# Second layer norm and first two feed-forward chunks drawn into the last attention block; zero points unpacked once

## Chip, cores and metric

One NeuronCore of a Trainium2 chip runs the whole program. The metric is the device time of one launch in microseconds (us). Before the change three runs took 1104.23, 1104.41 and 1106.26 us, with a median of 1104.41 us. In what follows PE is TensorE, ACT ScalarE, DVE VectorE, POOL GpSimd, and SP the engine whose queue issues most transfers (DMAs).

## What is computed

One transformer block over 1024 tokens of width 512 with adaptive layer norm: six modulation vectors come from one conditioning vector, attention runs over 32 query heads and 8 key heads, and the feed-forward part has 4-bit weights.

```python
mod = (_silu(L0_c) @ L0_wmod).reshape(1, 6, 1, -1)
sa, ca, ga, sb, cb, gb = (mod[:, i] for i in range(6))
h = layernorm(x) * (1 + ca) + sa
x = x + clamp(ga) * attention(h)          # causal, bias -slope * sqrt(distance)
h = layernorm(x) * (1 + cb) + sb
# weights: w[k, n] = (q[k, n] - (z[g, n] + 1)) * s[g, n], g = k // 128, 8 nibbles in an int32
gate, up = h @ Wg, h @ Wu                  # 512 -> 1376
x = x + clamp(gb) * ((gate * sigmoid(gate) * up) @ Wd).astype(float16)
```

## The kernel before

Every product that must be exact is made of three passes over a number split into a high and a low part (`h_hi`, `h_lo` and so on): `products` (lines 1304 to 1310) issues high by high, high by low and low by high.

**Attention.** The outer loop runs over 4 pairs of key heads. Within a pair there are 16 units: `n` 0 to 7 are the eight tiles of 128 tokens for head A, 8 to 15 those for head B, each with four query heads `g`; `i = n % 8` is the tile, so a unit with a larger `i` has longer rows. In unit `n` PE makes the scores of unit `n+1`, then the output product of unit `n-1` (`output_product`, lines 1419 to 1429), then the weighted sum of values of unit `n` (`attend`, lines 1400 to 1416). The softmax of unit `n+1` goes in between through DVE (`bias_and_minimum`, `invert`, `weights_lo`), ACT (`exponential`, `weights_hi`) and, for the last head of each unit, POOL (`last_head`, lines 603 to 612). SP then turns each head's weights by a transposing DMA (`turn`, line 466) into the tile that `attend` reads. DVE's `out_lo` (line 1101) makes the low part of the attended values, which `output_product` waits for, and `add_product` (line 1107) adds the result to `x`. Each engine executes its own list in the written order, and the engines meet only at semaphores.

**The seam.** After unit 15 of the last pair the second norm runs alone: SP and ACT load the three 1 MB parts of `w_mod` (lines 511 and 880), SP loads the first feed-forward weights (`load_gu`, lines 517 to 530), DVE finishes the statistics (lines 1235 to 1240) and normalises the rows (line 953), PE makes the modulation rows (line 1317), turns them into columns (1323), transposes the normalised rows (1340) and makes the gate as four full products (1331); ACT scales and shifts into `ln_f` (720), DVE and POOL split that into `h_hi`, `h_lo` (961, 964, 569).

**Feed-forward.** The 1376 inner columns are 10 chunks of 128 and one of 96. For a chunk, each of the gate and up weights goes through `dequantise` on DVE (lines 1210 to 1222): unpack the weights' nibbles, shift the zero points (1215), mask them (1218), subtract (1220), add one and scale (1222). ACT makes the high part (`gu_hi`, 852), POOL the low part (`gu_lo`, 650). PE then makes, for both halves of 512 tokens, gate and up (`gate_up`: 4 x 12 products a chunk); ACT takes the sigmoid, DVE multiplies twice (1260, 1265), ACT and POOL split the result (869, 657). Last, 11 down chunks of 24 products (1534 to 1536) and the residual. DVE's list for a chunk is: dequantise both matrices of chunk c+1, then the two halves of chunk c.

Of the kernel before, what the change touches and what calls it, by code (L numbers as in the profile page):

```python
# [12 lines left out]
P = 128  # L13
S = 1024
# [10 lines left out]
FFN_PAIRS = NC_FULL // 2 - 1  # L25
# [17 lines left out]
GATE_B_BANK = 3  # L43
WARM_UP = 10
MOD_BANK = 6
O_BANK, Y_BANK = 4, 7
# [4 lines left out]
NORM_PARTS = [[slice(0, 4), slice(4, 8)], [slice(0, 8)]]  # L51
# [119 lines left out]

def score_width(i):
    return (i + 1) * P if i < 4 else (i + 1) * P // 2


def build(nc, x_in, w_qkv, w_o, qw, sc, zr, c_in, w_mod, sqrt_dist, head_table, ident_in, shift_in, out):
# [12 lines left out]
    x = place("x", [P, NT, H], F32)  # L189
    h_hi = place("h_hi", [P, KT, S], F32R)  # L190
# [9 lines left out]
    silu_c = place("silu_c", [P, KT], F32)  # L200
    base = at[0]


    q_hi = place("q_hi", [P, G, S], F32R)
    q_lo = place("q_lo", [P, G, S], F32R)
    k_hi = place("k_hi", [P, S], F32R)
    k_lo = place("k_lo", [P, S], F32R)
    v16 = place("v16", [P, 2, 2, NT, D], F16)
    rows = place("rows", [P, HALVES, HALF], F32)
# [31 lines left out]
    o_scale = place("o_scale", [P, 1], F32)  # L241
    assert at[0] <= (nc.sbuf_usable_end() if callable(nc.sbuf_usable_end) else nc.sbuf_usable_end), at[0]
# [13 lines left out]

    at[0] = base
    wmod2 = place("wmod2", [P, 3, KT, H], F32, base)
    silu_b2 = place("silu_b2", [P, KT, P], F32, base + 3 * KT * H * 4)
    mod_rows2 = place("mod_rows2", [1, 2, H], F32, base + 3 * KT * H * 4 + KT * P * 4)  # L260
    t_hi = place("t_hi", [P, NCH, S], F32R)
    t_lo = place("t_lo", [P, NCH, S], F32R)

    ln_f2_at = at[0] - LNF * HALF * 4
    ln_f2 = place("ln_f2", [P, LNF, HALF], F32, ln_f2_at)
    xn2 = place("xn2", [P, XNB, H], F32, ln_f2_at - XNB * H * 4)
# [3 lines left out]
    act1 = place("act1", [P, HALF], F32)  # L270
    assert at[0] <= ring_at
    at[0] = ring_at
    s4 = place("s4", [P, 2, 2, KT, P], F16)
    z4 = place("z4", [P, 2, 2, KT, P // PACK], I32)
    nib = place("nib", [P, KT * P], I32)
    znib = place("znib", [P, 2, KT * P], I32)
    dif = place("dif", [P, KT * P], F32)
    wf = place("wf", [P, 2, KT * P], F32)
    shifts = place("shifts", [P, 1 + PACK], I32)
# [7 lines left out]
    zd = place("zd", [P, 2, H // PACK], I32)  # L287
# [8 lines left out]
    assert at[0] <= (nc.sbuf_usable_end() if callable(nc.sbuf_usable_end) else nc.sbuf_usable_end), at[0]  # L296

# [71 lines left out]
    shifts_loaded = sem("shifts_loaded")  # L369
# [63 lines left out]
    with block:  # L433
# [3 lines left out]
        def _(sp):  # L437
# [42 lines left out]
            load_wo(0, A)  # L480
            for r in range(NU):
                if load_unit(r) < 0:
                    load_use(0, r)
            for g in range(G):
                turn(0, 0, g)

            def unit(it, n, final):
# [7 lines left out]
                if nxt < UNITS or not final:  # L495
                    for g in range(G):
                        turn(it, nxt, g)
                if n == 1:
                    load_wo(it, B)
                if n == NT + 2 and not final:  # L500
                    load_wo(it + 1, A)

# [6 lines left out]
            sp.wait_ge(s_done, PAIRS * HEADS)  # L509
            for j, m in enumerate((4, 3)):  # L510
                sp.dma_start(wmod2[:, j, :, :], wm[:, m, :, :]).then_inc(mod_loaded[m], 16)

            sp.wait_ge(proj_done, PAIRS * NF)
            sp.wait_ge(wo_ready, PAIRS * 2 * G + G)
            sp.dma_start(shifts[:, :], shift_in).then_inc(shifts_loaded, 16)

            def load_gu(c, par, width, count):
                sp.wait_ge(wf_ready, count)
                for m in range(2):
                    cols = bass.ds(c * P, width)  # L520
                    for k in range(KT):
                        src = qw[m][k * ROWS:(k + 1) * ROWS, cols]
                        sp.dma_start(q4[:, par, m, k, 0:width],
                                     src.unsqueeze(1).to_broadcast([ROWS, PACK, width])
# [1074 lines left out]
```

## Time and profile before

| what | value |
|---|---|
| median of three runs | 1104.41 us |
| the profiled execution: its own time | 1103.83 us |
| its span, first to last instruction | 1102.0 us |
| mean granted PE clock | 0.995 |
| PE busy | 1065.2 us, 97% |
| DVE busy | 811.8 us, 74% |
| ACT busy | 575.8 us, 52% |
| POOL busy | 461.2 us, 42% |
| last attention product of unit 14 starts | at 867.6 us of the span |
| first feed-forward product starts | at 903.4 us |
| first down product starts | at 1035.4 us |

The profile gives, for one execution, each instruction's start and duration and what ended the wait ahead of it. A busy PE says little by itself, since a matmul's end is modelled and the next begins before it; where the list of PE shows a gap, and the distance from one start to the next, say more. Times in us count from the start of the span, so that stages can be compared by where they begin.

### The profile page before, as it was taken

What the parts mean: (1) busy time and instruction counts of PE and PEld (TensorE: products, weight loads), DVE (VectorE), ACT (ScalarE), POOL (GpSimd) and SP (SyncE); (2) the same over time, 40 slices, a digit from 0 to 9 for tenths busy, and PEclk for the clock granted to TensorE, in tenths of its full rate; (3) what the DMA queues carried; (4) which work ended last, traced back from release to release, by engine and by line L of the source; (5) the groups of instructions that cost most, each with busy time, mean ns of one, the idle gap of its engine ahead of it and who ended that gap; (6) DMA issues with size and microseconds to landing.
All of it is one profiled execution on the core that took longest, in us unless ns stands there. A gap on an engine that the chain in (4) does not pass through costs nothing.

```text
span 1102.0 us, 15609 instructions
## 1 busy us (share of the span) xinstructions
PE 1065.2 (97%) x5076; PEld 812.5 (74%) x5076; DVE 811.8 (74%) x1820; ACT 575.8 (52%) x1091; POOL 461.2 (42%) x415
## 2 busy tenths in 40 slices
PE   6899999999999999999999999999999889999998
PEld 3688777777887777778777777887776447777786
DVE  6577768784777688667767784877588588888876
ACT  3266557663666466556646663766477442223212
POOL 2372525452534355443435462526241224444421
PEclk9899999999999999999999999999999999999999
DMA  7237755873756476728664784556447943333132
GB/s 261 79 86 153 135 118 112 166 140 75 154 117 138 97 156 130 139 69 153 126 141 90 164 147 98 125 117 127 101 87 128 204 102 68 78 68 83 43 95 77
DMA packets 396459, 130.81 MB, mean 119 GB/s; under 512 B 332924, under 2 KB 385660, under 8 KB 396380
## 3 DMA queue, kind: packets, MB, share of 16 engines
q1 hardware_dynamic: 393692, 124.98, 54.2%
q10 hardware_dynamic: 2688, 4.84, 1.3%
q8 instruction: 42, 0.69, 0.3%
q14 instruction: 37, 0.30, 0.1%
HBM read 52.17 MB, written 2.10 MB: 49 GB/s over the span
## 4 chain that ended last, share of the span: by engine, by line
PE 81%; DVE 12%; issue 2%; DMA 1%; ACT 1%; SPq 1%; POOL 1%; DVEq 0%; ACTq 0%
PE ps L1307 15%; PE ps L1309 15%; PE ps L1308 15%; PE ps L1413 5%; PE ps L1414 5%; PE ps L1415 5%; PE ps L1426 5%; PE ps L1427 5%; PE ps L1428 5%; DVE znib L1218 2%; PE ps L1534 2%; PE ps L1535 2%; PE ps L1536 2%; DVE znib L1215 1%; DVE dif L1220 1%
## 5 line engine op out<-in xcount | busy, mean ns | idle before, releaser
L755 ACT ACTIVATE rows<-rows,low 128x128 f32<-128x128 f32 (+7 forms) x256 | 196.1, 766 | 93.9 <-DVE low L1074 93.5
L1074 DVE CUSTOM_DVE_ANT_0 rows<-ps,sdist,consts 128x128 f32<-128x128 f32 (+7 forms) x256 | 204.0, 816 | 55.0 <-PE ps L1309 53.3
L1095 DVE SCALAR_TENSOR_TENSOR p<-rows,inv_up,p 128x128 f16<-128x128 f32 (+5 forms) x192 | 179.0, 933 | 19.1 <-ACT p L772 16.5
L772 ACT ACTIVATE p<-rows,inv_up 128x128 f16<-128x128 f32 (+5 forms) x192 | 148.1, 771 | 55.4 <-DVE inv_up L1088 55.2
L608 POOL TENSOR_SCALAR rows<-rows,inv_up 128x128 f32<-128x128 f32 (+3 forms) x64 | 52.5, 821 | 277.6 <-DVE inv_up L1088 277.6
L1307 PE MATMUL ps<-k_hi,q_hi 128*128 128x512 f32 (+4 forms) x384 | 141.5, 369 | 3.7 <-DVE k_lo L1056 2.9
L1307 PE MATMUL ps<-h_hi,w_hi 128*128 128x512 f32 x320 | 128.9, 403 | 4.0 <-DVE h_lo L964 4.0
L1309 PE MATMUL ps<-k_hi,q_lo 128*128 128x512 f32 (+4 forms) x384 | 131.3, 342 | 0.0
L1308 PE MATMUL ps<-k_lo,q_hi 128*128 128x512 f32 (+4 forms) x384 | 131.0, 341 | 0.0
L1308 PE MATMUL ps<-h_lo,w_hi 128*128 128x512 f32 x320 | 126.8, 396 | 0.0
L1309 PE MATMUL ps<-h_hi,w_lo 128*128 128x512 f32 x320 | 126.6, 396 | 0.0
L581 POOL TENSOR_SCALAR w_hi<-w_raw 128x512 fp32r<-128x512 f32 x72 | 52.0, 722 | 142.1 <-DMA w_raw<-w_qkv_dram 142.1
L611 POOL TENSOR_TENSOR p<-rows,p 128x128 f16<-128x128 f32 (+3 forms) x64 | 82.4, 1288 | 59.5 <-ACT p L770 59.5
L1426 PE MATMUL ps<-wo_hi,o_hi 128*128 128x512 f32 x256 | 101.5, 396 | 4.0 <-DVE o_lo L1101 4.0
L1427 PE MATMUL ps<-wo_lo,o_hi 128*128 128x512 f32 x256 | 100.6, 393 | 0.0
L1428 PE MATMUL ps<-wo_hi,o_lo 128*128 128x512 f32 x256 | 100.4, 392 | 0.0
L584 POOL TENSOR_TENSOR w_lo<-w_raw,w_hi 128x512 fp32r<-128x512 f32 x72 | 95.1, 1320 | 6.0
L1101 DVE SCALAR_TENSOR_TENSOR o_lo<-ps,o_scale,o_hi 128x512 fp32r<-128x512 f32 x64 | 47.7, 746 | 55.6 <-ACT o_hi L786 55.6
L1307 PEld LDWEIGHTS ps<-k_hi,q_hi 128*128 128x128 f32 x384 | 72.5, 189 | 16.6 <-issue 5.0
L770 ACT ACTIVATE p<-rows 128x128 f16<-128x128 f32 (+3 forms) x64 | 43.7, 683 | 71.1 <-POOL rows L608 70.2
L1307 PE MATMUL ps<-h_hi,gu_hi 128*128 128x512 f32 (+1 forms) x176 | 70.3, 400 | 7.7 <-POOL gu_lo L650 6.3
L786 ACT ACTIVATE o_hi<-ps,o_scale 128x512 fp32r<-128x512 f32 x64 | 43.7, 682 | 65.1 <-PE ps L1415 65.1
(144 smaller groups left out, 2347.2 us busy)
## 6 DMA issues: line engine op xcount, KB each, us to landing
w_raw<-w_qkv_dram SPq DMA_DIRECT2D x72, 256.0 KB, 3.4
wo_raw<-w_o_dram SPq DMA_DIRECT2D x8, 1024.0 KB, 5.8
wmod<-w_mod_dram ACTq DMA_DIRECT2D x4, 1024.0 KB, 7.6
q<-gate_q_dram SPq DMA_DIRECT2D x40, 64.0 KB, 2.3
q<-up_q_dram SPq DMA_DIRECT2D x40, 64.0 KB, 3.6
qd<-down_q_dram SPq DMA_DIRECT2D x10, 256.0 KB, 3.2
x<-x_dram SPq DMA_DIRECT2D x8, 256.0 KB, 3.8
wv_raw<-w_qkv_dram SPq DMA_DIRECT2D x8, 256.0 KB, 3.9
```

The source lines that it names most:

```text
L584: pool.tensor_tensor(w_lo[:, slot, :, :], w_raw[:, slot, :, :], r32(w_hi[:, slot, :, :]), ALU.subtract).then_inc(w_ready, 1)
L611: pool.tensor_tensor(pair_of(h, w, 2 * w), row_of(h, w), pair_of(h, 0, w), ALU.subtract).then_inc(p_lo_pool, 1)
L755: nc.scalar.activation(e, e, ACT.Exp, scale=-1.0, bias=low[:, i % 2, g:g + 1], accum_out=rowsum[:, i % 2, g:g + 1]).then_inc(exp_done, 1)
L772: ins = nc.scalar.activation(pair_of(h, 0, w), row_of(h, w), ACT.Copy, scale=inv_up[:, i % 2, g:g + 1])
L1074: dve.tensor_tensor_reduce(out=halves(row_of(h, w), nb), in0=ps[:, bank:bank + nb, 0:wb], in1=halves(sdist[:, S - w:S], nb), scale=consts[ ...
L1095: dve.scalar_tensor_tensor(out=pair_of(h, w, 2 * w), in0=row_of(h, w), scalar=inv_up[:, i % 2, g:g + 1], in1=pair_of(h, 0, w), op0=ALU.mul ...
L1307: pe.matmul(out_ap, l_hi, r_hi, start=(n == 0), stop=False)
L1308: pe.matmul(out_ap, l_hi, r_lo, start=False, stop=False)
L1309: ins = pe.matmul(out_ap, l_lo, r_hi, start=False, stop=(n == len(terms) - 1))
L1426: pe.matmul(ps[:, Y_BANK, :], o1, w1, start=(g == 0), stop=False)
L1427: pe.matmul(ps[:, Y_BANK, :], o1, w2, start=False, stop=False)
L1428: ins = pe.matmul(ps[:, Y_BANK, :], o2, w1, start=False, stop=(g == G - 1))
```

## The change, part by part

It has four parts.

1. **Second norm inside the last units.** The three parts of `w_mod` are loaded in twelve pieces of 256 KB on SP, one behind each transposing DMA of units 11 to 13. Statistics are finished per tile by DVE behind each addition. POOL makes the inverse root by a power and one correction step (seven small instructions, for tiles 0 to 3, 4 and 5, 6, and 7) and normalises the rows itself, tiles 0 to 3 in unit 12. PE makes all three modulation rows as one-row products ahead of `output_product(14)`, and the gate by one product with a single row of weights. The rows of the first 512 tokens are transposed on both sides of `attend(15)`.
2. **Weights of chunks 0 and 1 in the last unit.** SP issues the loads of chunk 0 among the transposes of unit 15, and DVE's list in unit 15 takes three of the first four matrices, between `out_lo(14)` and `out_lo(15)`.
3. **Order of the first feed-forward places.** `PLACES` is (chunk 0, half 0), (chunk 1, half 0), (chunk 0, half 1), (chunk 1, half 1); after that the order is unchanged. The transposes of the second half stand between the first and the second place.
4. **Zero points once.** All zero points are unpacked in pair 0 (nine small DVE instructions), stored to DRAM as float16 with the one added, and each chunk loads them as float16. `dequantise` has three DVE instructions instead of five.

```diff
+PLACES = [(0, 0), (1, 0), (0, 1), (1, 1)] + [(c, half) for c in range(2, NCH) for half in range(2)]
...
 SP, unit(it, n, final)
                     for g in range(G):
                         turn(it, nxt, g)
+                        if final and NT + G - 1 <= n < NT + G + 2:
+                            j = n - (NT + G - 1)
+                            sp.wait_ge(proj_done, PAIRS * NF)
+                            sp.dma_start(wmod2[:, j, g, :], w_mod.rearrange("(k p) (m n) -> p m k n", p=P, m=6)
+                                         [:, (4, 3, 5)[j], g, :]).then_inc(mod_loaded[(4, 3, 5)[j]], 16)
+                        if final and n == UNITS - 2 and g % 2 == 1:
+                            sp.wait_ge(proj_done, PAIRS * NF)
+                            sp.wait_ge(wo_ready, PAIRS * 2 * G + G)
+                            sp.wait_ge(z1_stored, 3 * 16)
+                            load_gu(0, g // 2)
...
 POOL, unit(it, n, final), behind last_head(it, n + 1)
+                if final and n == NT + G:
+                    pool.wait_ge(s_done, (PAIRS - 1) * HEADS + (NT + G) * G)
+                    second_rstd(slice(0, 4), 0)
+                    for t in range(NT // 2):
+                        second_rows(t)
...
 ACT, last unit
+                    second_norm_begins()
                     out_hi(it, n)
...
+            def second_norm_begins():
+                for j in range(3):
+                    act.wait_ge(row2_done, j + 1)
+                    nc.scalar.activation(mod_rows2[0:1, j, :], ps[0:1, ROW_BANKS[j], :], ACT.Copy
+                                         ).then_inc(row2_moved, 1)
+                hi_weights(0, 0)
+                hi_weights(0, 1)
...
+                second_norm(0)
+                second_norm(1)
...
 DVE, dequantise
                 dve.tensor_scalar(of(nib[0:rows, 0:size]), q, shifts[0:rows, 0:1], 15, ALU.logical_shift_right,
                                   ALU.bitwise_and).then_inc(dq_step, 1)
-                dve.tensor_tensor(zv.rearrange("p (k a b) -> p k a b", k=groups, b=PACK), z4d, sh,
-                                  ALU.logical_shift_right).then_inc(dq_step, 1)
-                dve.tensor_scalar(zm, zv, 15, None, ALU.bitwise_and).then_inc(dq_step, 1)
+                dve.tensor_tensor(of(dif[0:rows, 0:size]), of(nib[0:rows, 0:size]), z, ALU.subtract
+                                  ).then_inc(dq_step, 1)
+                dve.tensor_tensor(of(w[0:rows, 0:size]), of(dif[0:rows, 0:size]), s, ALU.mult).then_inc(wf_ready, 1)
...
 PE, last unit
+                    second_modulation_rows()
                     output_product(it, n - 1)
+                    second_modulation()
+                    second_transposes(0, (0, 1))
                     attend(it, n)
+                    second_transposes(0, (2, 3))
                     output_product(it, n)
...
+            gate_up(0)
+            pe.wait_ge(x_added, PAIRS * UNITS + 1)
+            second_transposes(1, range(KT))
+            for p in range(1, 2 * NCH):
+                gate_up(p)
```

The order of instructions shows two places. On PE, the list before runs from the last output product through the seam to the first feed-forward product (`wmod` is the modulation weights, `xn` the normalised rows, `gu_hi` a feed-forward weight):

```order
4137 L1428 MATMUL ps<-wo_hi,o_lo 128x512
4138 L1317 MATMUL ps<-wmod_104,silu_c 1x512 x8
4139 L1323 MATMUL ps<-ident,mod_rows_106 128x1 x8
4140 L1340 MATMUL ps<-ident,xn_110 128x128 x32
4141 L1331 MATMUL ps<-wmod_104,silu_b_105 128x512 x4
4142 L1307 MATMUL ps<-h_hi,gu_hi 128x512
```

In the changed kernel the modulation rows stand behind the weighted sum of unit 14, ahead of its output product:

```order
4088 L1572 MATMUL ps<-pt_even,v_70 128x512
4089 L1573 MATMUL ps<-pt_even,v_70 128x512
4090 L1469 MATMUL ps<-wmod_112,silu_c 1x512 x12
4091 L1584 MATMUL ps<-wo_hi,o_hi 128x512
4092 L1585 MATMUL ps<-wo_lo,o_hi 128x512
```

So PE has 12 one-row products there, where its old list had 8 of them behind the last output product. The rest of the modulation and the first transposes follow that output product, ahead of the weighted sum of unit 15:

```order
4102 L1586 MATMUL ps<-wo_hi,o_lo 128x512
4103 L1477 MATMUL ps<-ident,mod_rows_113 128x1 x8
4104 L1481 MATMUL ps<-mod_rows_113,ones 128x512
4105 L1489 MATMUL ps<-ident,xn_0_114 128x128 x2
4106 L1489 MATMUL ps<-ident,xn_1_115 128x128 x2
4107 L1489 MATMUL ps<-ident,xn_2_116 128x128 x2
4108 L1489 MATMUL ps<-ident,xn_3_117 128x128 x2
4109 L1571 MATMUL ps<-pt_odd,v_70 128x512
```

The four full gate products became one, and nothing of the modulation is left behind the last output product.

On DVE, in the last unit of the changed kernel, from the addition of tile 6 (`x<-ps,x`) to the low part of unit 15's attended values (`o_lo`); `mod_cols` are the modulation columns, `nib`, `dif`, `wf` the three steps of dequantising:

```order
1517 L1234 TENSOR_TENSOR x<-ps,x 128x512
1518 L1237 BN_STATS stats<-x 128x6
1519 L1239 BN_AGGR moments<-stats 128x2
1520 L1329 TENSOR_SCALAR mod_cols<-ps 128x4
1521 L1331 COPY mod_cols<-ps 128x4
1522 L1088 CAST h_hi<-ln_f_122 128x512
1523 L1091 TENSOR_TENSOR h_lo<-ln_f_122,h_hi 128x512
1524 L1088 CAST h_hi<-ln_f_122 128x512
1525 L1307 TENSOR_SCALAR nib<-q_134,shifts 128x512
1526 L1310 TENSOR_TENSOR dif<-nib,z_129 128x512
1527 L1313 TENSOR_TENSOR wf<-dif,s_128 128x512
1528 L1228 SCALAR_TENSOR_TENSOR o_lo<-ps,o_scale,o_hi 128x512
```

Before, `o_lo` stood directly behind the first two of these rows. Ahead of them, too, the first two matrices of chunk 0 are dequantised now (six instructions, 1511 to 1516).

## Rows read from the trace of the kernel before

**Rows 1.** The page's first part: busy time, share of the span, instructions.

```profile
PE 1065.2 (97%) x5076; PEld 812.5 (74%) x5076; DVE 811.8 (74%) x1820; ACT 575.8 (52%) x1091; POOL 461.2 (42%) x415
```

**Rows 2.** Timeline of PE at the seam: start, duration, line; in brackets the wait.

```profile
867.58 0.38 PE L1415 MATMUL ps<-pt_even,v 128*128 128x512 f16 x1
870.39 0.79 PE L1426 MATMUL ps<-wo_hi,o_hi 128*128 128x512 f32 x1 [2.44 <-DVE o_lo L1101]
...
875.86 0.38 PE L1413 MATMUL ps<-pt_odd,v 128*128 128x512 f16 x1 [0.91 <-DMA pt_odd<-p]
...
882.76 0.50 PE L1426 MATMUL ps<-wo_hi,o_hi 128*128 128x512 f32 x1 [1.56 <-DVE o_lo L1101]
...
885.71 7.03 PE L1317 MATMUL ps<-wmod,silu_c 128*1 128x512 f32 x16
...
893.75 1.53 PE L1340 MATMUL ps<-ident,xn 128*128 128x128 f32 x12
...
899.51 3.67 PE L1331 MATMUL ps<-wmod,silu_b 128*128 128x512 f32 x8 [0.78 <-issue]
903.38 0.47 PE L1307 MATMUL ps<-h_hi,gu_hi 128*128 128x512 f32 x1 [0.20 <-issue]
...
907.98 0.51 PE L1307 MATMUL ps<-h_hi,gu_hi 128*128 128x512 f32 x1 [1.60 <-POOL gu_lo L650]
...
912.20 0.47 PE L1307 MATMUL ps<-h_hi,gu_hi 128*128 128x512 f32 x1 [1.17 <-issue]
```

**Rows 3.** Stretches: busy time of each engine, granted PE clock, DMA share, GB/s.

```profile
871.00:874.00 3.00, 3.00 (x9) 2.38 (x8) 0.00 (x0) 0.00 (x0) 0.20 (x1) 0.54 0.66 127
```

**Rows 4.** Timeline of PE: two chunks' second matrices, and the second down chunk.

```profile
943.50 0.40 PE L1309 MATMUL ps<-h_hi,gu_lo 128*128 128x512 f32 x1
944.48 0.50 PE L1307 MATMUL ps<-h_hi,gu_hi 128*128 128x512 f32 x1 [0.58 <-POOL gu_lo L650]
944.82 0.39 PE L1308 MATMUL ps<-h_lo,gu_hi 128*128 128x512 f32 x1
...
1015.78 0.50 PE L1307 MATMUL ps<-h_hi,gu_hi 128*128 128x512 f32 x1 [0.58 <-POOL gu_lo L650]
...
1042.53 0.50 PE L1534 MATMUL ps<-d_hi,t_hi 128*128 128x512 f32 x1 [1.56 <-POOL d_lo L678]
```

**Rows 5.** POOL groups by shape: busy us, mean ns, idle before and its releaser.

```profile
L650 POOL TENSOR_TENSOR gu_lo<-wf,gu_hi 128x512 fp32r<-128x512 f32 x20 | 28.8, 1442 | 71.4 <-ACT gu_hi L852 71.4
...
L608 POOL TENSOR_SCALAR rows<-rows,inv_up 128x512 f32<-128x512 f32 x8 | 5.6, 697 | 35.2 <-DVE inv_up L1088 35.2
```

**Rows 6.** Who waited for whom: total us, times, longest us.

```profile
ACT gu_hi L852 <- DVE wf L1222: 65.5, 21, 6.3
```

**Rows 7.** DVE groups by shape, columns as in rows 5.

```profile
L1218 DVE TENSOR_SCALAR znib<-znib 128x512 int32<-128x512 int32 x30 | 33.2, 1108 | 1.0
...
L1215 DVE TENSOR_TENSOR znib<-z,shifts 128x512 int32<-128x512 int32 x20 | 15.8, 791 | 0.0
```

**Rows 8.** Durations of single lines on DVE: min/median/max in ns.

```profile
L964 DVE TENSOR_TENSOR h_lo<-ln_f,h_hi x12: 691/693/1665, 23.4 to 908.6; 128x512 fp32r<-128x512 f32 x12
...
L1095 DVE SCALAR_TENSOR_TENSOR p<-rows,inv_up,p x192: 340/1009/2117, 52.8 to 865.0; 128x128 f16<-128x128 f32 x24, 128x256 f16<-128x256 f32 x24, 128x384 f16<-128x384 f32 x24, 128x512 f16<-128x512 f32 x24
```

**Rows 9.** Timeline of SP's queue: the last transpose, the first feed-forward loads.

```profile
871.22 1.79 SPq L466 DMA_TRANSPOSE pt_odd<-p  x1
...
875.37 2.62 SPq L523 DMA_DIRECT2D q<-gate_q_dram  x4
```

**Rows 10.** The chain that ended last, in order of time: start, duration.

```profile
884.02 5.70 DMA z<-up_z_dram
```

**Rows 11.** Page part 6, transfers: KB each, median us from issue to landing.

```profile
wmod<-w_mod_dram SPq DMA_DIRECT2D x2, 1024.0 KB, 7.1
```

**Rows 12.** Timeline of DVE: the first split of the second half of tokens.

```profile
905.66 0.42 DVE L961 CAST h_hi<-ln_f 128x512 fp32r<-128x512 f32 x1
```

**Rows 13.** Timeline of POOL: its wait ahead of unit 14's last head.

```profile
853.70 1.02 POOL L608 TENSOR_SCALAR rows<-rows,inv_up 128x896 f32<-128x896 f32 x1 [8.82 <-DVE inv_up L1088]
```

More of the change, by code:

```diff
@@ L974, in _ @@
             for half in range(2):
-                tiles = NORM_PARTS[0][half]
+                tiles = NORM_PARTS[half]
                 for t in range(tiles.start, tiles.stop):
@@ L997, in _ @@
                                      op0=ALU.mult, op1=ALU.add).then_inc(bound_step, 1)
[L998 to L999 removed]
+            for k in range(2 * KT):
+                split_rows(0, k, ln_f)
             dve.wait_ge(mod_done, 2)
@@ L1282, in _ @@
+            activate(0)
+            for k in range(KT, 2 * KT):
+                split_rows(1, k, ln_f2)
+            activate(1)
+            for c in range(2, NCH):
+                for m in range(2):
+                    dequantise_gu(c, m)
+                activate(2 * c - 2)
+                activate(2 * c - 1)
             dequantise_down(0)
-            ffn_chunk(FFN_PAIRS + 1, 0, C_LAST)
+            activate(2 * NCH - 2)
+            activate(2 * NCH - 1)
             for c in range(1, NCH):
@@ new lines, in second_modulation @@
+            def second_modulation():
+                for j in range(2):
+                    pe.wait_ge(row2_moved, j + 1)
+                    for f in range(KT):
+                        ins = pe.transpose(ps[:, COLS2_BANK, j * KT + f:j * KT + f + 1],
+                                           mod_rows2[0:1, j, f * P:(f + 1) * P], ident[0:1, 0:1])
+                ins.then_inc(cols2_done, 1)
+                pe.wait_ge(row2_moved, 3)
+                pe.matmul(ps[:, GATE_B_BANK, :], ones[0:1, :], mod_rows2[0:1, 2, :], start=True, stop=True
+                          ).then_inc(gate_b_done, 1)
@@ new lines, in second_transposes, with transpose_rows @@
+            def second_transposes(half, parts):
+                for t in range(half * 4, half * 4 + 4):
+                    pe.wait_ge(xn2_ready, t + 1)
+                    c = (t % 4) * P
+                    for f in parts:
+                        ins = pe.transpose(ps[:, LN_BANK(half, f), c:c + P], xn2[t][:, f * P:(f + 1) * P],
+                                           ident[:, :])
+                ins.then_inc(xn2_turned, 1)
+            def transpose_rows(half):
+                for t in range(half * 4, half * 4 + 4):
+                    pe.wait_ge(xn_ready, t + 1)
@@ L1524, in _, with gate_up @@
-            for it in range(NC_FULL // 2):
-                for par in range(2):
-                    gate_up(it, par, P)
-            gate_up(NC_FULL // 2, 0, C_LAST)
+            def gate_up(p):
+                (c, half), bank = PLACES[p], 2 * (p % 4)
+                par, width = c % 2, width_of(c)
+                tok = slice(half * HALF, (half + 1) * HALF)
+                if c == 0:
+                    wait_h(1, half)
+                pe.wait_ge(act_ready, p + 1)
+                for m, done in ((0, gate_done), (1, up_done)):
+                    pe.wait_ge(wf_split, 2 * c + m + 1)
+                    products(ps[0:width, bank + m, :],
+                             [(gu_hi[:, par, m, k, 0:width], gu_lo[:, par, m, k, 0:width],
+                               h_hi[:, k, tok], h_lo[:, k, tok]) for k in range(KT)]).then_inc(done, 1)
```

575 lines of the change are left out of this document (317 added, 258 removed).

## The prediction, made before the changed kernel ran

> **What bounds the kernel now.** I read the page first: PE is busy for 97% of the span [rows 1], which says that time can be won only where PE's list has gaps or holds work that can go. So I read PE's timeline at the seam next. From the end of the weighted sum of unit 14 (867.58 + 0.38 = 867.96) to the first product for the second half of tokens (912.20) PE needs 44.2 us [rows 2]. In this stretch the reader is to see waits of 2.44 and 1.56 for `o_lo`, 0.91 for a transposed tile, 1.60 and 1.17 for low parts of weights and of `h`, and about 17.7 us from the last output product's end near 885.7 to the first feed-forward product (903.38), in which nothing but the second norm and modulation runs. Behind the wait of 2.44 the granted clock is 0.54 for 3 us [rows 3], much of it at 1.2 instead of 2.4 GHz, so that the output product of unit 14 takes 875.86 - 0.91 - 870.39 = 4.56 us where that of unit 15 takes 885.71 - 882.76 = 2.95 [rows 2].
>
> In the feed-forward part the same timeline shows one gap in each chunk: 0.98 from start to start where the pace is 0.23, and 0.34 for the next, so 0.75 + 0.11 = 0.86 us lost, ahead of the second matrix of a chunk [rows 4]. It comes eight times, the last at 1015.78, in steps of (1015.78 - 944.48)/6 = 11.9 us [rows 4]. The named releaser is POOL, but POOL waited 71.4 us for ACT there [rows 5], and ACT 65.5 us for DVE's `wf` [rows 6]: DVE's list is the end of that chain. The second down chunk waits 1.56 the same way [rows 4].
>
> **What the change does to each part.**
>
> *Zero points.* Two of DVE's five instructions for a matrix go: on average 0.79 + 1.11 = 1.9 us, 3.8 us for a chunk [rows 7]. The gap that it has to close is 0.86. What is left of DVE's list is 2 x 3 passes of at most 0.69 for dequantising (0.69 is an undisturbed pass of 512 [rows 8]) and 4 for activation, about 7 us of a chunk for which PE needs 48 x 0.23 = 11.0. PE then sets the pace. POOL's four passes of about 1.44 [rows 5] fit in 11.0 too. So 8 x 0.86 = **6.9 us** go. The second down chunk's chain gets 1.9 shorter, against a wait of 1.56 and 0.11 of slow start: **1.7 us**. The float16 zero points are four times the bytes of the packed ones, but these loads are issued a chunk and more ahead, so I price them at nothing; if that cover were gone, the wait would stand on DVE's first pass.
>
> *The seam on PE.* I lay the new list out from 867.96, with durations from [rows 2]: 12 one-row products, of which 8 took 7.03 (in 16 records), 10.5; two output products at full clock, 2 x 2.9; eight small transposes, 0.7, and the gate as one full product, 3.67/4 = 0.9; 32 transposes at 1.53/12, 4.1; the weighted sum of unit 15, 882.76 - 1.56 - 875.86 less the last product's tail, 5.2; and the two first feed-forward places, 24 products each, 2 x 5.6. That is 38.4 us. The 10.5 stand where PE waited 2.44 and then ran slowly, so those losses are covered.
>
> Three waits remain in it. (a) `o_lo` of unit 15. DVE now has three matrices, an addition and two column blocks ahead of it. The loads of chunk 0's second matrix are issued behind the last transpose, which is pushed from 871.22 to about 873 by six loads ahead of it (four of them take 2.62 [rows 9]); issue ends near 879, and I take them as landed at 882, three later, where a crowded one took 5.70 [rows 10]. From there DVE needs 6 passes (4.1), addition and statistics (1.4), small ones (0.5), an ACT pass (0.8), two casts and a subtraction (0.42 [rows 12], 0.69 [rows 8]: 1.5), a third matrix (2.0) and `o_lo` itself (0.7): 11.0, so 893. PE by its own work is ready at 890: a wait of 3.0. Had the loads landed at 879.5, the chain through ACT would leave 0.6; at 885, 6. (b) The first half of `h`: DVE's last cast, then one POOL pass of about 1.4 [rows 5], behind the output product: 1.2, bounds 0.5 and 2.5. (c) The second half of `h`: from the first cast (905.66 [rows 12]) to the product that needs all of it (912.20 [rows 2]) are 6.5 us; with ACT's first pass ahead and without its waits I take 6.8, under which lies the second place's 5.6: 1.3, bounds 0.5 and 1.9.
>
> So 38.4 + 5.5 = 43.9 us, and the third place begins at 911.9. Before, the second half began at 912.20 with one place of 5.6 less done. Gain at the seam: 0.3 + 5.6 = **5.9 us**.
>
> *What it costs.* Twelve pieces of 256 KB now stand between the transposes of units 12 to 14. No row shows such a collision. From below it is nothing (the earlier 2 x 1 MB landed in 7.1 us [rows 11], and the early pieces find room between the heads); I take 0.5 for all three units, nearest to a transfer that fits, and from above 2. DVE's aggregation, eight small instructions of the seam before, now stands in each unit behind a wait for the statistics, where DVE is nearly full: an estimate of 0.3. POOL's seven small instructions and four passes of 0.70 [rows 5] fall into the gap of 8.82 us ahead of unit 14's last head [rows 13]; no row shows a power on POOL. I take 0.3 for each small one, so 2.1 + 2.8 = 4.9, which fits.
>
> DVE beside POOL is dearer than alone: the subtraction of `h_lo` takes 0.69 at its median and 1.67 at most, and `weights_lo` up to 2.12 [rows 8]. The four POOL passes meet three `weights_lo` of unit 14. I take one collision of 0.7, with bounds of 0 and 2.8 (all four). The Trainium skill ("SBUF — State Buffer", section "Who interferes with whom") says that a DVE instruction with two SBUF inputs and a GpSimd instruction that reads SBUF exclude each other for a whole instruction. By that all four could block, and the sum would be 2.1 us worse; the rows agree with the kind of delay, and do not say how many meet.
>
> Unpacking the zero points, nine small DVE instructions and seven transfers, lies in pair 0 where PE is full: 0.2. Costs together **1.7 us**, bounds 0 and about 5.
>
> *Sum.* 6.9 + 1.7 + 5.9 - 1.7 = 12.8 us. The profiled execution took 1103.83 (span 1102.0), so 1091.0. The median of the runs shown is 0.6 above that execution, which is small against the range.
>
> **Rivals.**
>
> *The seam brings nothing.* DVE takes its list in order, and one late load holds the addition of tile 6, the columns and `o_lo`. If chunk 0's loads land 5.9 us later than I take them, near 888, the whole gain at the seam is gone. For it speaks that the crowded load took 5.70 [rows 10]; against it that the 2 MB on SP's queue that crowded it have moved to earlier units. Time: 1091.0 + 5.9 = 1096.9. The same would follow if a power on POOL took about 6 us, since POOL's list then holds back the last tiles and the low parts.
>
> *The feed-forward gaps stay.* POOL is the named releaser [rows 4], and its passes are unchanged. If ACT's or POOL's part of the chain were the bound, 6.9 would stay: 1097.9. Against it speak the waits of POOL and ACT in [rows 5, 6].
>
> *Slower: the transposes wait behind the pieces.* Place: units 12 to 14 of the last pair, where `attend` needs four transposed heads. If a queue that carries transposes let each wait until the pieces ahead had landed, a unit would lose up to what 1 MB takes, 7.1 us [rows 11], 21.3 in three units in place of my 0.5: 1091.0 + 20.8 = 1111.8. It decides from (12.8 + 0.5) / 3 = 4.4 us a unit. Against it speaks that the list of SP in earlier pairs mixes weight loads with transposes, and that PE's waits for transposed tiles are as short as 0.91 [rows 2].
>
> **How the numbers follow.** The forecast has 0.70, the seam without gain 0.13, gaps that stay 0.10, slower 0.04, and 0.03 that gains and new waits cancel within 0.2%, about 2.2 us, which is what a measurement of this kernel can tell from no change. Waits (a) to (c) at their lower ends (1.6 instead of 5.5) and costs at nothing give 12.8 + 3.9 + 1.7 = 18.4, so 1085.4; at their upper ends (10.4) and costs of 4.5 they give 12.8 - 4.9 - 2.8 = 5.1, so 1098.7. The rivals at 1096.9 and 1097.9 lie within that. The range is 1085.5 to 1099. Faster by over 0.2%: 0.93; within: 0.03; slower: 0.04.
>
> **What would show it.** In the profile after: no gap at a chunk's second matrix, chunks 11.0 us apart; one-row products directly behind the weighted sum of unit 14 and no stretch at half clock there; the first feed-forward product at 867.96 + 10.5 + 2.9 + 1.6 + 1.0 + 5.2 + 1.0 + 3.0 + 2.9 + 1.2 = 897.3, if the units before kept their time (it was at 903.38); the third place near 912; a first down product 20 places of 5.5 later, near 1022. Wrong would be: waits for `pt` in units 12 to 14 above 1 us each; DVE's first dequantising pass later than 885; chunks that remain 11.9 apart; a POOL power of several us.

## The result and the profile after

| | before | after |
|---|---|---|
| median of 20 runs each | 1105.30 us (1102.95 to 1107.11) | 1103.47 us (1100.17 to 1105.49) |
| ratio after to before | | 0.9981, 95% interval 0.9972 to 0.9989 |
| profiled execution, span | 1103.83, 1102.0 | 1100.18, 1098.4 |
| PE, DVE, POOL busy | 1065.2, 811.8, 461.2 | 1069.6, 768.3, 478.1 |

The change gains 0.2% where I forecast 12.8 us, 1.2%; that is the case to which the prediction gave 0.03. The profiled execution of the change is one of its two shortest, so its sums lie 3.3 us under the median (that of the kernel before lies 1.5 under its own). To compare stages I cut both traces at the same four events: the weighted sum of unit 2 in pair 0, that of unit 11 in the last pair, the first feed-forward product, the first down product. The column of the forecast is the prediction's sum in these pieces (the seam 75.70 less 903.38 - 897.3, plus 1.5 of its costs; the feed-forward from 897.3 to 911.9 and 20 places of (123.15 - 6.9)/21; down less 1.7).

| stage, us | before | forecast | after | difference |
|---|---|---|---|---|
| lead, to unit 2 of pair 0 | 88.09 | 88.3 | 88.29 | 0 |
| attention, to unit 11 of the last pair | 739.59 | 739.6 | 742.84 | +3.2 |
| seam, to the first feed-forward product | 75.70 | 71.1 | 75.88 | +4.8 |
| feed-forward, to the first down product | 131.97 | 125.3 | 125.65 | +0.4 |
| down, to the last product's start | 61.68 | 60.0 | 60.72 | +0.7 |

So the loss has two places: attention, where I had looked at nothing, and the seam. First the seam, on the timeline of PE in the kernel after, as [rows 2] before:

```profile
868.61 0.38 PE L1571 MATMUL ps<-pt_even,v 128*128 128x512 f16 x1 [1.99 <-DMA pt_even<-p]
...
874.91 10.46 PE L1469 MATMUL ps<-wmod,silu_c 128*1 128x512 f32 x24
885.30 0.50 PE L1584 MATMUL ps<-wo_hi,o_hi 128*128 128x512 f32 x1
...
890.74 0.38 PE L1571 MATMUL ps<-pt_odd,v 128*128 128x512 f16 x1
...
902.00 0.80 PE L1584 MATMUL ps<-wo_hi,o_hi 128*128 128x512 f32 x1 [5.05 <-DVE o_lo L1228]
...
907.01 0.39 PE L1434 MATMUL ps<-h_hi,gu_hi 128*128 128x512 f32 x1
...
920.69 0.47 PE L1434 MATMUL ps<-h_hi,gu_hi 128*128 128x512 f32 x1 [0.56 <-issue]
```

The order is the one forecast, and the one-row products take 10.46 of a forecast 10.5. But the wait for `o_lo` of unit 15 is 5.05, and there is a wait of 1.99 for a transposed tile in unit 14 (another, of 1.10, stands in unit 12 at 842.70). What each wait did to the clock shows in stretches of the kernel after (columns as in [rows 3], granted PE clock third from the end):

```profile
869.00:873.00 4.00, 4.00 (x12) 1.51 (x11) 3.25 (x7) 2.22 (x4) 1.12 (x1) 0.57 1.05 212
...
896.00:902.00 6.00, 0.95 (x9) 0.71 (x7) 4.88 (x12) 4.46 (x7) 5.25 (x10) 0.82 0.34 82
902.00:905.00 3.00, 3.00 (x7) 2.42 (x8) 2.97 (x3) 0.00 (x0) 3.00 (x2) 0.50 0.63 151
905.00:908.00 3.00, 3.00 (x11) 2.34 (x11) 1.15 (x3) 0.00 (x0) 1.39 (x2) 0.72 0.32 74
```

Behind each of the two idle times PE runs at half clock, 1.2 GHz, for some 3 to 4 us. The output product of unit 15 takes 907.01 - 902.00 = 5.01 us against 2.95 in [rows 2]. DVE's timeline says why `o_lo` was late:

```profile
875.74 0.75 DVE L1228 SCALAR_TENSOR_TENSOR o_lo<-ps,o_scale,o_hi 128x512 fp32r<-128x512 f32 x1 [3.13 <-ACT o_hi L890]
890.38 0.48 DVE L1307 TENSOR_SCALAR nib<-q,shifts 128x512 int32<-128x512 int32 x1 [13.89 <-DMA z<-z]
...
895.23 0.68 DVE L1234 TENSOR_TENSOR x<-ps,x 128x512 f32<-128x512 f32 x1
...
901.21 0.74 DVE L1228 SCALAR_TENSOR_TENSOR o_lo<-ps,o_scale,o_hi 128x512 fp32r<-128x512 f32 x1
```

DVE waits 13.89 us for the zero points of chunk 0, loaded last, and starts at 890.38 where I had taken 882 (the prediction had named a first pass later than 885 as a sign of being wrong). The rest of its list, 901.21 + 0.74 - 890.38 = 11.6 us to the end of `o_lo`, is near the forecast 11.0. SP's queue after (start, duration, transfer) shows where the load stood, against [rows 9]. A merged row runs from the first start to the last end, gaps included, so the four transposes for unit 15 (`pt_odd`) are shown one by one:

```profile
865.09 3.56 SPq L507 DMA_TRANSPOSE pt_odd<-p  x1
869.29 1.81 SPq L507 DMA_TRANSPOSE pt_odd<-p  x1
871.27 2.91 SPq L544 DMA_DIRECT2D q<-gate_q_dram  x4
874.22 0.59 SPq L547 DMA_DIRECT2D s<-gate_s_dram  x1
874.86 0.50 SPq L550 DMA_DIRECT2D z<-z  x1
875.41 4.11 SPq L507 DMA_TRANSPOSE pt_odd<-p  x1
879.56 2.26 SPq L507 DMA_TRANSPOSE pt_odd<-p  x1
881.99 2.53 SPq L544 DMA_DIRECT2D q<-up_q_dram  x4
884.56 0.59 SPq L547 DMA_DIRECT2D s<-up_s_dram  x1
885.20 0.50 SPq L550 DMA_DIRECT2D z<-z  x1
```

The reader is to see that the first matrix's six loads take 4.1, that the transpose right behind them is the longest (4.11), and that the last load is issued at 885.20, not near 879. In the feed-forward part the gaps of [rows 4] are gone: behind the third place's first two products no start on PE's timeline is more than 0.24 from the one before, up to the first down product. The second down chunk waits 0.61 instead of 1.56:

```profile
1038.92 0.50 PE L1688 MATMUL ps<-d_hi,t_hi 128*128 128x512 f32 x1 [0.61 <-POOL d_lo L753]
```

Attention has no new wait at all between unit 2 and unit 11, and still takes 3.25 us more. Start of the weighted sum in both units, before and then after:

```profile
88.09 0.39 PE L1413 MATMUL ps<-pt_even,v 128*128 128x512 f16 x1
...
827.68 0.39 PE L1413 MATMUL ps<-pt_odd,v 128*128 128x512 f16 x1
```

```profile
88.29 0.39 PE L1571 MATMUL ps<-pt_even,v 128*128 128x512 f16 x1
...
831.13 0.39 PE L1571 MATMUL ps<-pt_odd,v 128*128 128x512 f16 x1
```

The difference grows evenly: 0.93, 1.87 and 2.82 us at unit 2 of pairs 1, 2 and 3. Taken kind by kind over the starts on PE's timeline, the products of the projections (`h` against `w`, 128x512) lie 0.2335 us apart instead of 0.2307, a mean over some 780. The scores (0.2302 to 0.2298) and the weighted sums (0.2167 to 0.2166) keep their pace, the output products go from 0.2290 to 0.2296. Added up over the stage, the projections give 2.5 of the 3.25 us, the output products 0.44, the value projections and scores 0.3. The change does not touch the projections. What it does is to place five small tensors, 224 bytes a partition, ahead of `base`, and so to move every tensor of attention by 224 bytes, while `h` keeps its place.

### The profile page after: what moved, and what is told of

It reads as the page before. It is cut to its first block, busy times and chain, and to the rows that moved or that the text cites. A ratio compares the mean times of both kernels' runs of the same rounds, so it can differ in the third digit from the quotient of the medians.

```text
span 1098.4 us, 15592 instructions
## 1 busy us (share of the span) xinstructions
PE 1069.6 (97%) x5078; PEld 813.2 (74%) x5078; DVE 768.3 (70%) x1753; ACT 576.0 (52%) x1090; POOL 478.1 (44%) x452
## 4 chain that ended last, share of the span: by engine, by line
PE 88%; DVE 4%; DMA 2%; SPq 2%; POOL 1%; ACT 1%; issue 1%; ACTq 0%; DVEq 0%
PE ps L1434 17%; PE ps L1436 17%; PE ps L1435 17%; PE ps L1571 5%; PE ps L1572 5%; PE ps L1573 5%; PE ps L1584 5%; PE ps L1585 5%; PE ps L1586 5%; PE ps L1688 2%; PE ps L1689 2%; PE ps L1690 2%; DMA pt_even<-p 1%; SPq L507 1%; DVE p L1222 1%
## 5 line engine op out<-in xcount | busy, mean ns | idle before, releaser
L1435 PEld LDWEIGHTS ps<-k_lo,q_hi 128*128 128x128 f32 x384 | 72.7, 189 | 6.8
L1436 PEld LDWEIGHTS ps<-k_hi,q_lo 128*128 128x128 f32 x384 | 72.6, 189 | 5.2
```

The lines of the kernel that those rows point to most:

```text
L1435: pe.matmul(out_ap, l_hi, r_lo, start=False, stop=False)
L1436: ins = pe.matmul(out_ap, l_lo, r_hi, start=False, stop=(n == len(terms) - 1))
```

## The experiments

Times are medians, ratios are against the kernel before run beside it (median 1104.6 to 1105.3), with 95% intervals. All edits are to the kernel after, unless said otherwise. Stage times are cut as above; the attention, feed-forward and down stages repeat to 0.1 us from kernel to kernel where nothing in them was edited, while the lead varies from 88.09 to 92.66 between profiles.

### The place of the matrices in SBUF

**small_last**: the small tensors behind all others.

```
-    shifts, neg_half, var_eps, neg_mean, r_tmp    ahead of base
+    shifts, neg_half, var_eps, neg_mean, r_tmp    behind z1, the last tensor
```

> The changed kernel with its five small new tensors (224 bytes a partition) put behind all others, so that every tensor of the attention part lies at the address it had before; nothing else differs. Theory P (the place in SBUF sets PE's pace): products of the projections come back from 0.2337 to 0.2306 us from start to start, the last pair's unit 11 begins near 827.7 instead of 831.1, and the time is about 3.3 us below that of the change, near 1100. Rival: the slower pace is a matter of the execution or of other engines' work; then the pace stays near 0.2337 and the time near 1103.5. The feed-forward tensors move too (their base falls by 224 bytes): by theory P the third product of a k step there falls from 0.239 towards 0.229 as well, up to 2 us more.

Measured: 1096.76, ratio 0.9927 (0.9915 to 0.9939). The attention stage is back at 739.57, the projections at 0.2307, the feed-forward stage falls from 125.65 to 123.86. The kernel's start and end of the stage:

```profile
88.33 0.39 PE L1571 MATMUL ps<-pt_even,v 128*128 128x512 f16 x1
...
827.90 0.39 PE L1571 MATMUL ps<-pt_odd,v 128*128 128x512 f16 x1
```

**before_pad**: to the kernel before, `at[0] += 224` ahead of `base`.

> The kernel before with 224 unused bytes a partition ahead of the attention tensors; nothing else differs. Theory P: projections at 0.2337 us from start to start instead of 0.2306, attend of the last pair's unit 11 near 831 instead of 827.7, and the time 3 us or more above the kernel before, ratio 1.003. Rival (the pace is the execution's own, or comes from other work in the change): ratio 1.000, pace 0.2306.

Measured: 1107.57, ratio 1.0027 (1.0016 to 1.0037); projections 0.2335; 742.85 in the attention stage, the very time of the change:

```profile
88.09 0.39 PE L1414 MATMUL ps<-pt_even,v 128*128 128x512 f16 x1
...
830.94 0.39 PE L1414 MATMUL ps<-pt_odd,v 128*128 128x512 f16 x1
```

Theory P holds both ways: unused bytes alone cost the kernel before 3.3 us of attention. Its feed-forward stage does not change (131.96), though its products slow from 0.2296 to 0.2333: there DVE sets the pace, and a slower PE only fills its gaps.

Which property of the address counts, I asked with four more places (**base_0**, **base_128**, **base_192**: the bases of attention and feed-forward tensors moved as the name says; **h_and_base**: `h` and the bases both moved by 64).

```
 base_0      eps_col, silu_c and the small tensors behind z1
 base_128    small_last and   at[0] += 64   ahead of base
 base_192    small_last and   at[0] += 128  ahead of base
 h_and_base  small_last and   at[0] += 64   ahead of h_hi
```

> small_last with 64 unused bytes ahead of the attention and feed-forward tensors, so that their bases stand at 128 modulo 512 (the weights' tiles then begin at the same place modulo 512 as the rows of h, whose address does not change); in small_last it is 64, in the change 288. Theory S (PE's pace falls when the weights and the moving rows share their place modulo 512): projections slower than 0.2309 from start to start. Theory D (what counts is how far the tile lies from a multiple of 512 bytes): between 0.2306 and 0.2337, time 1097 to 1100. Rival (only some addresses far apart matter): pace and time as small_last, 1096.8.

> The changed kernel with the bases of attention and feed-forward tensors at a multiple of 512 bytes (0 modulo 512; 64 in small_last, 288 in the change). Theory D (nearer to a multiple of 512 is faster): projections at or below 0.2306, time 1094 to 1097. Theory S (nearness to the place of h, 128 modulo 512, costs): also at or below 0.2306. If the pace is above 0.2309, both are wrong and the pattern is another.

> small_last with the bases at 192 modulo 512 (h stays at 128). Measured so far: 0 gives 0.2329 for the projections from start to start, 64 gives 0.2307, 128 gives 0.2287, 288 gives 0.2335. Theory H (the distance of the weights' place from that of h modulo 512 decides): 64 away on the other side, so near 0.2307 and 1096.8. Theory B (the base's own address decides, with its best place somewhere between 128 and 288): 0.2287 or less, 1094 or less.

> small_last with 64 unused bytes ahead of h, so that h moves to 192 and the bases to 128 modulo 512, their distance staying at 64. Theory H (distance): projections near 0.2307, time near 1096.8. Theory B (the weights' own address): 0.2287, time near 1094, as base_128.

| kernel | bases, `h` mod 512 | base less `h` | projections, us apart | attention | feed-forward | time | ratio |
|---|---|---|---|---|---|---|---|
| base_0 | 0, 128 | -128 | 0.2329 | 742.31 | 125.59 | 1101.17 | 0.9964 (0.9951 to 0.9977) |
| small_last | 64, 128 | -64 | 0.2307 | 739.57 | 123.86 | 1096.76 | 0.9927 (0.9915 to 0.9939) |
| h_and_base | 128, 192 | -64 | 0.2308 | 739.57 | 123.77 | 1097.10 | 0.9928 (0.9909 to 0.9947) |
| base_128 | 128, 128 | 0 | 0.2287 | 737.37 | 122.71 | 1093.97 | 0.9894 (0.9875 to 0.9914) |
| base_192 | 192, 128 | +64 | 0.2333 | 741.05 | 125.63 | 1099.16 | 0.9952 (0.9936 to 0.9968) |
| the change | 288, 128 | +160 | 0.2335 | 742.84 | 125.65 | 1103.47 | 0.9981 (0.9972 to 0.9989) |

Theories S and D fall: the projections are fastest where their weights share their place modulo 512 with `h`, and a multiple of 512 is no good place. Theory B falls with h_and_base: the same base of 128 gives 0.2287 or 0.2308, by where `h` lies. Theory H is half right: for the projections the distance decides (h_and_base and small_last agree to 0.0001 and 0.00 us in the attention stage), but its sign counts too, +64 costs as much as +160 and -64 only half. This is not the whole account. The scores and the output products, whose operands both lie in the moved group, change less and in another order, and base_128 has them at 0.2286 and 0.2277 where h_and_base has 0.2302 and 0.2289, though these operands have the same addresses in both. The value projections (`h` against `wv`, 128x256) add up to the least at +64 (38.4 us of the stage) and the most at -128 (39.7). By what mechanism the places act stays open. That it is a matter of the remainder was not varied by itself, but the gate and up matrices of zeros_only below, at 157248, and those of small_last, at 67136, are 176 x 512 bytes apart and have one pace, 0.2289 and 0.2291.

### Zero points alone

**zeros_only**: the kernel before with the unpacking in pair 0 and the three-instruction dequantising; the gate and up matrices at their old place, the down ones three times 512 bytes further on.

```
-  dve.tensor_tensor(zv..., z4d, sh, ALU.logical_shift_right)
-  dve.tensor_scalar(zm, zv, 15, None, ALU.bitwise_and)
-  dve.tensor_tensor(dif[...], nib[...], zm, ALU.subtract)
-  dve.scalar_tensor_tensor(out=w..., in0=dif..., scalar=-1.0, in1=s, op0=ALU.add, op1=ALU.mult)
+  dve.tensor_tensor(of(dif[...]), nv, z, ALU.subtract)
+  dve.tensor_tensor(of(w[...]), of(dif[...]), s, ALU.mult)
```

> The kernel before with the zero points alone: unpacked once in pair 0 and loaded as float16, two of DVE's five instructions for a matrix gone; all else, addresses of every matrix that PE reads included, as before. My terms: the eight gaps of 0.86 and the wait of the second down chunk go, also those of the seam's two matrices (2 x 1.9 on DVE, partly hidden), the unpacking costs 0.2: 8.4 us from gaps and wait, and 0 to 3 at the seam, so 1094 to 1097. Rival (the gap's chain runs through ACT or POOL): gaps stay, time 1103 or more.

Measured: 1097.79, ratio 0.9934 (0.9915 to 0.9952), 0.8 above the expected 1097. The seam, where 0 to 3 us were expected, gained nothing (76.32 against 75.70). The feed-forward stage falls by 8.63 (131.97 to 123.34: the eight gaps, and waits of its first chunk), down by 0.96. The unpacking shows in the kernel after: from the weighted sum of unit 0 to that of unit 2 it takes 88.29 - 66.65 = 21.64 instead of 88.09 - 67.41 = 20.68, most of it a wait for `o_lo` behind DVE's nine small instructions.

```profile
66.65 0.39 PE L1571 MATMUL ps<-pt_even,v 128*128 128x512 f16 x1
...
84.02 0.50 PE L1584 MATMUL ps<-wo_hi,o_hi 128*128 128x512 f32 x1 [0.60 <-DVE o_lo L1228]
```

Since small_last, which has the whole change, stands at 0.9927, the moved second norm brought next to nothing while the loads of chunk 0 came late: the zero points gave what was left of the gain.

### The loads of chunk 0 and the pieces

**one_earlier**: pieces and loads a unit earlier.

```
-  if final and NT + G - 1 <= n < NT + G + 2:
-      j = n - (NT + G - 1)
+  if final and NT + G - 2 <= n < NT + G + 1:
+      j = n - (NT + G - 2)
...
-  if final and n == UNITS - 2 and g % 2 == 1:
+  if final and n == UNITS - 3 and g % 2 == 1:
```

> The changed kernel with the twelve pieces of the modulation matrix and the loads of the first feed-forward chunk each issued one unit earlier (pieces between the transposes for units 11 to 13, chunk 0 between those for unit 14). Theory L (the loads of chunk 0 land late because their issue stands behind the transposes for unit 15): DVE's first dequantising pass begins behind its own work at 876 to 879 instead of 890.4, the wait of 5.05 for the low part of output 15 falls to at most 1, the stretch at half clock behind it goes, and the time falls by 6 to 8 us. Rival W (DVE's list, not the load, is the bound there: three matrices, columns and two splits ahead of that low part): the wait falls by less than 2. What the pieces cost should move with them to units 11 to 13, about 2 us either way.

Measured: 1099.71, ratio 0.9952 (0.9940 to 0.9965), a gain of 3.8 where 6 to 8 were expected; the seam stage 72.21 instead of 75.88. Theory L holds: DVE's first pass (883.91) stands directly behind its `o_lo` (883.24) and waits for no load, and the wait for `o_lo` of unit 15 falls to 1.6. It does not fall to the expected 1, because DVE's third matrix now waits 2.53 for its load. And loads now stand between the transposes for unit 14, and that unit waits 4.13 for a transposed tile where it had waited 1.99.

**pieces_behind**: the four pieces of a matrix behind the fourth transpose, for units 11 to 13.

```
-  one piece behind each turn(it, nxt, g), n = 11..13
+  four pieces behind the loop over g,      n = 10..12
```

> The changed kernel with the four pieces of a matrix all issued behind the fourth transpose for a unit (for units 11 to 13) instead of one behind each transpose (for units 12 to 14). Theory Q (a transpose lands late because a piece of 256 KB stands ahead of it in the queue): PE's waits for pt in the last pair's units 12 and 14 (1.10 and 1.99, the latter followed by half clock) fall below 0.5 together, and the weighted sum of unit 14 begins about 2 us sooner against unit 11; time 2 to 4 us lower, more if the loads of chunk 0 also come sooner. Rival (low parts from POOL and DVE are late there for another reason, the statistics in DVE's list): the waits stay, and the time changes by under 1.

Measured: 1102.42, ratio 0.9973 (0.9962 to 0.9983), no change that the intervals can tell from the change's. The waits for transposed tiles fall from 1.10 and 1.99 to 0.66 and 0.56, the way theory Q says though not below 0.5 together, so PE reaches the seam sooner, and there it waits 8.1 for `o_lo` instead of 5.05: the loads of chunk 0 end the wait in either case.

**chunk0_early**: small_last, with the loads of chunk 0 where SP is idle.

```
-  load_gu(0, g // 2) behind the second and fourth transpose for unit 15
+  q of the gate behind the transposes for unit 10
+  q of up, then s and z of both, behind those for unit 11
```

> small_last with the loads of the first feed-forward chunk taken out of the transposes for unit 15: the packed weights of its gate matrix are issued behind the transposes for unit 10 of the last pair, those of the up matrix and the scales and zero points behind the transposes for unit 11; the twelve pieces stay where the change has them. Theory L (late loads hold DVE's list, and plain loads between transposes hold the transposes): DVE's first dequantising pass begins behind its own work near 873 instead of 887.1, the wait for the low part of output 15 falls from 7.7 to at most 1.6, the transposes for unit 15 issue at 1.5 each instead of 3, and the time is 5 to 8 us below small_last, 1089 to 1092. Rival W (DVE's own list is the bound): the wait falls by less than 2, time 1095 or more. Rival N (an early load pushes the transposes for units 12 and 13): waits for pt above 2 there, and the gain is halved.

Measured: 1091.66, ratio 0.9876 (0.9858 to 0.9894), 5.1 us below small_last. DVE no longer waits for a load:

```profile
874.66 0.75 DVE L1234 SCALAR_TENSOR_TENSOR o_lo<-ps,o_scale,o_hi 128x512 fp32r<-128x512 f32 x1 [1.46 <-ACT o_hi L896]
875.33 1.22 DVE L1313 TENSOR_SCALAR nib<-q,shifts 128x512 int32<-128x512 int32 x1
...
895.25 0.75 DVE L1234 SCALAR_TENSOR_TENSOR o_lo<-ps,o_scale,o_hi 128x512 fp32r<-128x512 f32 x1 [0.42 <-ACT o_hi L896]
```

The wait for `o_lo` is 0.69, and W falls. The transposes for unit 15 have nothing between them now and take 3.06, 1.93, 2.41 and 1.71, in sum 9.1 against 11.7 in the change: shorter, though not the expected 1.5 each. From the first start to the last end they still take 12.26, because the queue waits for heads; the fourth starts at 876.29, where POOL's last head ends at 876.27. The transpose behind the first matrix's loads takes 4.16 in small_last and 4.10 in pieces_behind, as the 4.11 of the change. Rival N is there too: unit 12 waits 2.10 for its transposed tile, the granted clock behind it is 0.52 from 842 to 844, and from unit 11 to unit 14 PE loses 4.2 us more than in small_last.

**chunk0_early_behind**: chunk0_early with four pieces behind the fourth transpose (units 12 to 14).

> chunk0_early with the four pieces of a matrix issued behind the fourth transpose for units 12 to 14 instead of one behind each. Theory Q (a piece ahead of a transpose delays it): against chunk0_early PE's waits for pt in units 12 and 14 (0.84 and 1.28 in small_last) fall below 0.7 together, and the time by 1 to 2 us, to 1088 to 1091. Rival: the waits keep their size, time within 0.5 of chunk0_early.

Measured: 1091.21, ratio 0.9870 (0.9851 to 0.9889). The seam stage falls from 72.19 to 69.05, with one wait of 0.94 for a transposed tile left (unit 14; below 0.7 was expected); the medians differ by only 0.45 with intervals that overlap. The lead of its profile was 1.2 longer, so the trace shows 2.0 less in all. Whether the pieces' order is worth more than the medians say stays open. The seam now is what the prediction drew:

```profile
866.74 0.38 PE L1577 MATMUL ps<-pt_even,v 128*128 128x512 f16 x1 [0.94 <-DMA pt_even<-p]
871.36 10.46 PE L1475 MATMUL ps<-wmod,silu_c 128*1 128x512 f32 x24
...
894.08 0.50 PE L1590 MATMUL ps<-wo_hi,o_hi 128*128 128x512 f32 x1 [0.69 <-DVE o_lo L1234]
898.20 0.47 PE L1440 MATMUL ps<-h_hi,gu_hi 128*128 128x512 f32 x1 [1.10 <-issue]
...
911.88 0.47 PE L1440 MATMUL ps<-h_hi,gu_hi 128*128 128x512 f32 x1 [0.67 <-issue]
```

**early_behind_128**: both findings together, chunk0_early_behind with `at[0] += 64` ahead of `base`.

> chunk0_early_behind with 64 unused bytes ahead of the attention and feed-forward tensors (bases at 128 modulo 512). If the two effects are independent: 1091.2 less the 2.8 us that base_128 won over small_last, 1088.4 (1087 to 1090). Rival (a faster PE only waits more for the softmax's engines): 1090 or more.

Measured: 1089.03, ratio 0.9857 (0.9842 to 0.9872), within the independent sum's 1087 to 1090. It is the fastest kernel here, 15.6 us below the one before. Its interval overlaps that of chunk0_early_behind, but in the traces attention and feed-forward are 3.35 us shorter. Attention takes 737.36, the seam 69.58, feed-forward 122.73, down 60.73.

## Why the prediction was wrong, step by step

**A step that was missing: the layout.** The list of parts had removals, additions and moves of instructions, and none for the five tensors that the diff puts ahead of `base`. That cost 3.25 us in attention and 1.8 in the feed-forward stage by the traces, and (0.9981 - 0.9927) x 1105 = 6.0 us by the ratios, as small_last shows against the change; before_pad shows the same 3.3 of attention on the kernel before. No row of the kernel before could have priced it, but the sum should have named it as a part that moves all addresses. The Trainium skill ("SBUF — State Buffer", section "Who interferes with whom") gives PE two independent read ports, one for the moving operand and one for weights, and says that PE never waits on anyone. Read as a rule on PE's pace, that leaves no room for the operands' places. The runs differ: with the same instructions the projections lie 0.2287 to 0.2335 us apart by addresses alone. The measurement decides.

**The failed step of the seam: "I take them as landed at 882".** DVE began at 890.38. Against unit 11 of the last pair, which itself came 3.45 late, the load came 4.9 later than assumed, nearly the 5.9 of the rival that the seam brings nothing. That rival happened: the seam takes 75.88 against 75.70. I had the start of the last transpose pushed from 871.22 to about 873; it began at 879.56. SP's queue in the kernel before holds what I should have laid out in full, the three transposes ahead of the one in [rows 9]:

```profile
860.67 2.71 SPq L466 DMA_TRANSPOSE pt_odd<-p  x1
865.05 1.98 SPq L466 DMA_TRANSPOSE pt_odd<-p  x1
867.08 2.58 SPq L466 DMA_TRANSPOSE pt_odd<-p  x1
```

The four fill the queue from 860.67 to 873.01, with two gaps of about 1.6 in which it waits for a head (the fourth starts at 871.22, where POOL's last head ends at 871.19). In the new order all four stand ahead of the second matrix's loads, and the first matrix's loads ahead of two of them. In the change the four begin 4.4 us later than before (3.45 of it from attention). The first matrix's loads take 4.1 where I had added some 2 for all of it, and the transpose behind them takes 4.11 where the same one took 2.58 before. Of the 4.9, 3.2 arose in the queue (its last issue ended at 885.70 instead of 879, 6.7 later, less the 3.45 of attention) and 1.7 in the landing, which came 4.7 behind that issue where I took 3.

**What the seam's 4.8 us over the forecast consist of.** Wait (a) is 5.05 instead of 3.0, so 2.05. The output product behind it runs at half clock, 5.01 instead of 2.87 in chunk0_early, so 2.1. Unit 12 comes 0.74 later (0.50 of it a longer wait for a transposed tile, the rest one for DVE's `low`) and unit 14 waits 1.11 longer for its tile than before, against 0.5 priced, so 1.35. The weighted sum of unit 14 runs partly at half clock, 874.91 - 868.61 = 6.30 against 4.62 in chunk0_early, so 1.7. Wait (b), priced at 1.2, is not there, because PE comes too late to wait. The collision (0.7) and the aggregation (0.3) did not show: unit 14's first three heads split at 1.15 to 1.18 us, as before, because POOL's four passes (852.50 to 855.53) fell almost wholly between them (851.18 to 852.33, and from 855.18 on). In sum 2.05 + 2.1 + 1.35 + 1.7 - 1.2 - 1.0 = 5.0. So the clock took nearly 4 us, and I had priced waits without what follows them, though [rows 3] shows it for the kernel before. That the late load is the cause and not DVE's list, one_earlier and chunk0_early show.

**The zero points** did what the step says. No gap is left; zeros_only measures 8.63 in the feed-forward stage. The forecast for that stage is met within 0.4 us only because two errors cancel: the slower products cost 1.8, and small_last is 1.4 below the forecast. The second down chunk kept 0.61 of its wait of 1.56; the term of 1.7 measured 0.96. The unpacking was priced at 0.2 and costs 1.0 (PE is full there, but `o_lo` is on its path).

**POOL.** I priced a small instruction at 0.3 and its work ahead of unit 14's last head at 4.9. It took from 848.67 to 855.53, 6.9 us, and still fitted the gap:

```profile
849.30 1.04 POOL L632 TENSOR_TENSOR std<-var_eps,neg_half 128x4 f32<-128x4 f32 x1
...
852.50 3.03 POOL L645 TENSOR_SCALAR xn<-x,neg_mean,rstd 128x512 f32<-128x512 f32 x4
857.90 1.01 POOL L690 TENSOR_SCALAR rows<-rows,inv_up 128x896 f32<-128x896 f32 x1 [2.36 <-DVE inv_up L1215]
```

**The other rivals.** The gaps did not stay. The transposes behind the pieces did cost, 0.5 to 1.1 us in units 12 and 14 plus the clock, far from the 4.4 from which that case decides.

**What of the forecast's mechanism stands.** With the two causes removed, chunk0_early_behind has the seam at 69.05 (forecast 71.1), waits (a) to (c) at 0.69, 1.10 and 0.67 (3.0, 1.2, 1.3), and 1091.21 against the forecast 1091.0. That nearness is partly luck, since the terms behind it are off in both directions. Not settled is what makes the lead vary by up to 4.6 us between profiles of kernels that do the same there, and with it how much of the difference between medians and traces it carries.

## What to carry to other kernels

List the layout among the parts of a change: one small tensor ahead of the big ones moves every address behind it, and here that cost about half of the forecast gain; compare the start-to-start pace of products that the diff does not touch. When loads are put between other transfers of a queue, read that queue's transfers one by one, lay the whole new order out, and let the loads start where it was idle. A wait on PE can cost more than its length: here half clock followed waits of 1.99 and 5.05, though none followed the 1.28 at unit 14 of chunk0_early (granted clock 1.00). A wait that is taken away can be worth nothing until the next to end has moved too, as in pieces_behind.

## What was not expected of the hardware

The pace of the projections depends on where their two operands lie: at a distance of 0 modulo 512 bytes it is 0.2287 us, at -64 0.2307, at -128 0.2329, at +64 0.2333, at +160 0.2335. A power of 1 to 4 elements a partition on POOL takes 0.72 to 1.04 us in the change (0.56 to 1.23 over all runs), the other small instructions beside it mostly 0.19 to 0.20. A transpose for unit 15 takes 1.7 to 3.6 us in SP's queue, and 4.1 to 4.3 where it stands right behind several plain loads (the six of a matrix in the change, small_last and pieces_behind, four pieces in chunk0_early_behind).
